# Dividing by the top-4 sum after the output products, and weighing the first unit between two groups' weights

**Profiler page.** One profiled execution on the slowest core, in us unless ns is written; L12 is line 12 of the kernel. 1 busy time (PEld: TensorE's weight loads), 2 busy tenths in 40 slices (PEclk: granted clock), 3 DMA queues, 4 the chain that ended last, 5 costly groups with the idle time before them and its releaser, 6 DMA issues.

```text
span 630.5 us, 9137 instructions
## 1 busy us (share of the span) xinstructions
PE 613.6 (97%) x3440; PEld 514.5 (82%) x3440; DVE 527.1 (84%) x506; ACT 426.9 (68%) x430; POOL 7.7 (1%) x17
## 2 busy tenths in 40 slices
PE   7989999999999999999999999999999999999897
PEld 4758888888878888888888888888888887995564
DVE  6988999999789988888888888888888884675774
ACT  4767888888577677677776677676776772361562
POOL 1000000000000000000000000000000000100000
PEclk9999999999999999999999999999999999999999
DMA  8997999997768999999999999998999995565000
GB/s 314 415 427 300 403 371 380 373 380 295 282 274 339 385 367 372 365 362 361 366 360 372 345 363 370 377 368 336 371 375 357 373 377 210 197 238 214 1 2 26
DMA packets 22928, 201.18 MB, mean 319 GB/s; under 512 B 2805, under 2 KB 3445, under 8 KB 8442
## 3 DMA queue, kind: packets, MB, share of 16 engines
q1 hardware_dynamic: 22906, 200.89, 82.2%
HBM read 200.48 MB, written 0.39 MB: 319 GB/s over the span
## 4 chain that ended last, share of the span: by engine, by line
PE 73%; DVE 9%; ACT 7%; issue 5%; DMA 4%; SPq 1%; POOL 0%; POOLq 0%; DVEq 0%; ACTq 0%
PE ps L1323 20%; PE ps L1324 19%; PE ps L1325 19%; DMA raw<-stream_d 4%; ACT whi L482 3%; DVE wlo L825 3%; PE ps L1631 2%; PE ps L1698 2%; PE ps L1806 2%; DVE wlo L888 1%; PE ps L1821 1%; ACT whi L488 1%; PE ps L1813 1%; DVE yb L1013 1%; DVE eb L990 1%
## 5 line engine op out<-in xcount | busy, mean ns | idle before, releaser
L825 DVE TENSOR_TENSOR wlo<-raw,whi 128x3072 fp32r<-128x3072 f32 (+4 forms) x103 | 333.0, 3234 | 43.0 <-ACT whi L482 42.2
L482 ACT ACTIVATE whi<-raw 128x3072 fp32r<-128x3072 f32 (+3 forms) x103 | 276.3, 2683 | 60.2 <-PE ps L1325 59.1
L1323 PE MATMUL ps<-whi,xTh 128*128 128x512 f32 (+2 forms) x420 | 163.6, 390 | 1.2 <-DVE wlo L825 0.7
L1324 PE MATMUL ps<-wlo,xTh 128*128 128x512 f32 (+2 forms) x420 | 158.4, 377 | 0.0
L1325 PE MATMUL ps<-whi,xTl 128*128 128x512 f32 (+2 forms) x420 | 158.3, 377 | 0.0
L1323 PE MATMUL ps<-whi,oTh 128*128 128x384 f32 x290 | 99.4, 343 | 0.3 <-DVE wlo L888 0.3
L1325 PE MATMUL ps<-whi,oTl 128*128 128x384 f32 x290 | 97.4, 336 | 0.0
L1324 PE MATMUL ps<-wlo,oTh 128*128 128x384 f32 x290 | 97.4, 336 | 0.0
L1323 PEld LDWEIGHTS ps<-whi,xTh 128*128 128x128 f32 x420 | 78.9, 188 | 16.7 <-DVE wlo L825 1.3
L1325 PEld LDWEIGHTS ps<-whi,xTl 128*128 128x128 f32 x420 | 78.7, 187 | 15.9
L1324 PEld LDWEIGHTS ps<-wlo,xTh 128*128 128x128 f32 x420 | 78.9, 188 | 14.1
(11 more groups left out here) (309 smaller groups left out, 592.4 us busy)
## 6 DMA issues: line engine op xcount, KB each, us to landing
raw<-stream_d SPq DMA_DIRECT2D x110, 1536.0 KB, 8.4
raw<-stream_d SPq DMA_DIRECT2D x18, 768.0 KB, 12.5
raw<-stream_d SPq DMA_DIRECT2D x3, 512.0 KB, 5.7
hTs<-rows_d SPq DMA_DIRECT2D x4, 384.0 KB, 10.5
gqm<-rows_d SPq DMA_DIRECT2D x4, 384.0 KB, 11.0
raw<-stream_d SPq DMA_DIRECT2D x1, 1472.5 KB, 5.9
raw<-stream_d SPq DMA_DIRECT2D x1, 1280.0 KB, 7.7
pa<-rows_d SPq DMA_DIRECT2D x3, 384.0 KB, 11.7
```

The costliest lines, as they stand in the source:

```text
L482: nc.scalar.activation(whi[:, k % S, 0:n], raw[:, k % R, 0:n], ACT.Copy).then_inc(hi_ready, 1)
L825: V.tensor_tensor(wlo[:, k % S, 0:n], raw[:, k % R, 0:n], whi[:, k % S, 0:n].bitcast(F32), ALU.subtract).then_inc(lo_ready, 1)
L1323: mm(out, sh, wh, start=first, stop=False, skip_group_check=shared)
L1324: mm(out, sh, wl, start=False, stop=False, skip_group_check=shared)
```

**Old kernel.**

| what | value |
|---|---|
| time, median of 3 | 632.87 us (632.41 to 632.99) |
| profiled execution | 632.26 us, its span 630.5 us |
| TensorE busy | 613.6 us (97%) |
| VectorE busy | 527.1 us (84%) |
| ScalarE busy | 426.9 us (68%) |
| TensorE's granted clock | 1.00 |
| VectorE, weighing (L1304) | 32 of 684 ns |
| ScalarE, GELU of a unit (L800) | 32 of 599 ns |

**Reference program.**

```python
z = jnp.einsum('nd,sdr->nsr', xf, P)              # 8 subspaces, 16 values
scores = jnp.einsum('nsr,smr->nsm', z, C)         # 64 experts in each
topv, topi = jax.lax.top_k(scores, K)             # K = 4
w = jax.nn.softmax(topv, axis=-1)
...
h = jax.nn.gelu(jnp.einsum('nsr,nskrh->nskh', z, W1g) + b1g)
yl = jnp.einsum('nskh,nskhr->nskr', h, W2g) + b2g
comb = jnp.einsum('nskr,nsk->nsr', yl, w)
comb = comb.reshape(xf.shape[0], S * R)
out = jax.nn.gelu(comb @ G1 + g1b) @ G2 + g2b
```

**Patch.** The exponentials of the four scores aren't divided before the weights are formed: the weights stay undivided, and the reciprocal of their sum is spread to 32 columns a subspace on VectorE, transposed by TensorE late in the loop, copied by ScalarE, and multiplied into the product sums by VectorE in place of ScalarE's copy. The subtraction and the exponential of the four top scores come later, the exponential between the GELUs of units 2 and 3. ScalarE copies the first group's weights after one GELU instead of three. VectorE weighs unit 0 before it copies the second group's weights. On TensorE the hidden product of unit 7 moves behind the first two spreadings.

```diff
+        rden, rdenT = gz[:, 0:256], gz[:, 256:512]
...
-            act.wait_ge(top_ready, 1)
-            nc.scalar.activation(t4, t4, ACT.Exp).then_inc(top_exp, 1)
             act.wait_ge(se_ready, 1)
             nc.scalar.activation(se, se, ACT.Exp).then_inc(se_exp, 1)
...
-            for d in range(3):
-                gelu(d, d)
+            gelu(0, 0)
             act.wait_ge(wT_out, 1)
             copy(wTs[:, 0:512], ps[:, 5, :], wT_copied[0])
+            gelu(1, 1)
+            gelu(2, 2)
+            act.wait_ge(top_ready, 1)
+            nc.scalar.activation(t4, t4, ACT.Exp).then_inc(top_exp, 1)
             for u in range(3, UNITS):
                 gelu(u, u % 4)
-            act.wait_ge(Y_out, UNITS)
-            copy(cT, ps[:, 6, 0:256], c_copied)
+            act.wait_ge(rdenT_out, 1)
+            copy(rdenT, ps[:, 0, 0:256], rdenT_copied)
...
-            V.tensor_tensor(t4.rearrange("p (s k) -> p s k", k=4), v3[:, :, 0:4], v3[:, :, 0:1].broadcast_to([P, 8, 4]),
-                            ALU.subtract).then_inc(top_ready, 1)
...
                 if g == 0:
-                    dve.wait_ge(top_exp, 1)
-                    link(V.tensor_reduce(tden, t4.rearrange("p (s k) -> p s k", k=4), AX, ALU.add))
-                    link(V.reciprocal(tden, tden))
                     dve.wait_ge(se_exp, 1)
                 gs = slice(256 * g, 256 * g + 256)
                 link(V.scalar_tensor_tensor(ww[:, gs], taken[:, gs], -3e38, se[:, gs], ALU.is_equal, ALU.mult))
-                link(V.tensor_tensor(by_s(ww[:, gs]), by_s(ww[:, gs]),
-                                     tden[:, 4 * g:4 * g + 4].unsqueeze(2).broadcast_to([P, 4, 64]), ALU.mult))
...
-            dve.wait_ge(wT_out, 2)
-            V.tensor_copy(wTs[:, 512:1024], ps[:, 7, :]).then_inc(wT_copied[1], 1)
...
-            for u in range(UNITS):
+            V.tensor_tensor(t4.rearrange("p (s k) -> p s k", k=4), v3[:, :, 0:4], v3[:, :, 0:1].broadcast_to([P, 8, 4]),
+                            ALU.subtract).then_inc(top_ready, 1)
+            weigh_hidden(0, 0)
+            dve.wait_ge(wT_out, 2)
+            V.tensor_copy(wTs[:, 512:1024], ps[:, 7, :]).then_inc(wT_copied[1], 1)
+            for u in range(1, UNITS):
                 weigh_hidden(u, u % 4)
+                if u == 4:
+                    dve.wait_ge(top_exp, 1)
+                    link(V.tensor_reduce(tden, t4.rearrange("p (s k) -> p s k", k=4), AX, ALU.add))
+                    V.reciprocal(rden.rearrange("p (s r) -> p s r", r=32),
+                                 tden.unsqueeze(2).broadcast_to([P, 8, 32])).then_inc(rden_ready, 1)
+            dve.wait_ge(rdenT_copied, 1)
+            dve.wait_ge(Y_out, UNITS)
+            V.tensor_tensor(cT, ps[:, 6, 0:256], rdenT, ALU.mult).then_inc(c_copied, 1)
...
-                for u in (4 + 2 * g, 5 + 2 * g):
+                for u in ((4,), (5, 6))[g]:
                     pe.wait_ge(gelu_done, u - 3)
                     hidden(u)
...
             spread_weights(0)
             spread_weights(1)
+            pe.wait_ge(gelu_done, 4)
+            hidden(7)
             pe.wait_ge(wT_copied[1], 1)
             spread_weights(2)
...
+                if u == UNITS - 6:
+                    pe.wait_ge(rden_ready, 1)
+                    pe.wait_ge(gelu_done, UNITS - 3)
+                    for g in range(2):
+                        ins = mm(ps[:, 0, g * P:(g + 1) * P], rden[:, g * P:(g + 1) * P], ident[:], start=True, stop=True)
+                    ins.then_inc(rdenT_out, 1)
```

More of the change, by code:

```diff
@@ L310, in build @@
         wcat_ready = sem("wcat_ready")
+        rden_ready = sem("rden_ready")
+        rdenT_out = sem("rdenT_out")
+        rdenT_copied = sem("rdenT_copied")
         wT_out = sem("wT_out")
```

**Outcome.** Change in run time: +0.5%.

The changed kernel took 636.53 us (median of 5, 635.57 to 637.97) against 632.87 us (632.09 to 633.19): slower by 3.66 us, ratio 1.005 with a 95% interval of 1.0028 to 1.0072. The execution profiled took 635.57 us, its span 633.8 us against 630.5 us.

What follows compares the result with a forecast made beforehand. The loop was taken as bound by TensorE at 1.7 us for two units. Later loop start +1.6 us, transposes about 0.15 us and division about 0.05 us made +1.8 us: 634.7 us, 8 times in 10 between 633.6 and 635.8.

Steps and rivals of the forecast that it cites:

- the loop starts later: Last stage: the fourth GELU comes late, so the loop's first spreadings start near 599.6 instead of 597.98 us, +1.6 us.
- the loop itself: Loop of spreadings: bound by TensorE at 1.7 us for two units, it gives nothing back of the late start.
- the end behind the loop: Two transposes before the last spreading add about 0.15 us, the division in place of a 0.38 us copy about 0.05 us.
- two table loads on ScalarE: Small exponential between third and fourth GELU: 1.28 + 0.23 + 1.28 = 2.8 us in which no GELU runs.
- smaller risk: TensorE has long pauses near 594 and 597 us; its granted clock, 1.0 so far, could fall; no size given.
- The earlier weights: VectorE, last stage: second group's weights ready about 1.5 us earlier than the 595.3 us at which TensorE transposes them.
- the case without the two loads: Both functions served without loads: fourth GELU early, VectorE's copy behind the first weighing decides, time about 633.3 us.

**Why the direction was right and the size too small.**

The prediction was 634.7 us, 1.8 us over the kernel before; measured were 636.53 us, 3.66 us over it. Its sum had three terms, and the profiled execution (3.3 us over) has a row for each:

| term | forecast | profiled execution |
|---|---|---|
| the loop starts later | +1.6 us | +1.42 us |
| the loop itself | 0 | +1.48 us |
| the end behind the loop | +0.2 us | +0.42 us |

**The main cause: two table loads on ScalarE, by their own length and, most likely, by the slow clock behind the pause that they make.** Moving the exponential of the four top scores between two GELUs put two loads of 1.28 us and the exponential of 0.23 us in a row, 2.8 us in which no GELU ran; TensorE waited 2.04 us for the fourth GELU. That loads alone can carry such a loss was tried in the unchanged kernel: with one exponential added at that place and nothing else it took 638.61 us instead of 633.35 us (ratio 1.0042 to 1.0099). In the changed kernel the lateness by itself costs 1.1 us: with the exponential put back, the executions at full clock (TensorE's mean granted clock 0.999 or 1.0) took 634.36 us (median of 4), and with the loads left in and 16 small products, which nothing reads, added in TensorE's pause, those at full clock took 635.45 us (median of 4). The prediction named this cause and sized it well: by the chain of this stage it expected the loop's first spreadings near 599.6 us, and they came at 599.40 us against 597.98 us before. But not all of this delay is the loads'. Counted from the stage's first products, the loop began after 9.87 us in the changed kernel, after 8.91 us with the exponential back and the reciprocal narrow, and after 8.39 us in the kernel before: 0.96 us are the loads', 0.52 us the rest of the new order's. The Trainium skill, "ScalarE: Activation LUTs", section "Table sets: the hidden batching unit", gives the rule: group activations by the set that holds their function. The trace agrees: exponential, GELU, exponential, GELU brought three loads, where two exponentials and then the GELUs brought one. The Trainium skill, same page, section "What ACT_TABLE_LOAD costs", gives 1283 ns for a load and about 1380 ns more for a drain. The trace agrees with the load's 1.28 us and not with the drain: the next activation starts 0.02 us after each load ends, so a switch costs 1.3 us here and not 2.7 us.

**The step that failed: that the loop "gives nothing back" and runs at its old pace.** The prediction put the loop at TensorE's 1.70 us for two units, a term of nothing, and named a falling clock only as a smaller risk outside the sum. The loop took 21.98 us instead of 20.50 us, 1.48 us more, nearly half of the loss. In the profiled execution the clock fell: TensorE had paused 1.17 us and 2.04 us, and from 599.6 to 603.1 us the clock was granted at 0.50 (1.2 GHz). It is hardly chance. In no execution of a kernel with the two loads and an unfilled pause did the mean clock stay full: none of 5 of the changed kernel, none of 7 with only the reciprocal made narrow, none of 8 with the loads put into the kernel before. It stayed full in 18 of 43 of the kernel before, in 4 of 10 with the exponential put back and in 4 of 10 with products put into the pause. But a mean clock does not say where the fall lay, and with products in the pause and the narrow reciprocal it was full in none of 6. That this pause brought the fall is read from its place and supported by the counts; it is not proved. The fall stood behind the pause in the profiled execution of the changed kernel and in that with only the reciprocal made narrow, and inside the longer pause of the kernel before with the loads put in. The two profiled executions with products in the pause had lost the clock already some 6 us ahead of it, so they don't tell what the products did for it.

**The missing term: a reciprocal of 256 values a partition.** The prediction had no term for it. It took 1.75 us, against 0.20 us on 8 values a partition followed by a copy of 0.29 us. At full clock it holds one pair of spreadings back by 0.88 us (2.58 us apart instead of 1.70 us). With the exponential back, making it narrow brought the executions at full clock from 634.36 us (before: 632.55 us) to 633.29 us (before: 632.48 us), so 1.0 us. In the changed kernel itself it hides behind the half clock: made narrow alone, its fastest execution was 635.54 us against 635.57 us. The timelines show the overlap. From unit 7's product to the loop's third pair of spreadings the changed kernel took 6.21 us, 6.20 us with the narrow reciprocal, 5.60 us with products in the pause and a full clock, and 4.73 us with that and the narrow reciprocal. So the loop would have lost 0.9 us to the reciprocal even at full clock, and of the 1.5 us only 0.6 us go away with the fall alone.

**The end of the loop was sized at half.** Transposes and division were put at 0.20 us together; they cost 0.42 us (5.50 against 5.08 us, from the last pair of spreadings ahead of the final weighings to the first dense product). The transposes ran as four products of 0.71 us together, not two, ahead of the last spreading, and VectorE waited 0.38 us for that.

**The earlier weights bought nothing.** The prediction expected the second group's weights about 1.5 us earlier, and VectorE did finish them at 593.8 instead of 595.3 us. Yet their transposes came at 595.07 instead of 595.35 us, for they stand behind two hidden products that wait for GELUs, which the new order puts behind the weights' copy. And VectorE copies the transposed weights only after it has weighed unit 0: with the loads and the wide reciprocal undone, TensorE waited 0.98 us for this copy, where it had waited 0.33 us before. What is left of the change then took 633.29 us at full clock against 632.48 us (634.08 against 633.35 us over all executions, ratio 0.9987 to 1.0027, so the remaining 0.8 us is not resolved by the medians of all). The prediction had named this copy, with about 633.3 us, for the case without the two loads. The mechanism was right; that the number was met is partly luck, for it stood 0.4 us above the kernel before, and measured were 0.8 us, with the wide reciprocal gone as well.

**What stays open.** The profiled execution explains 3.3 us. The median is 0.96 us above it, at the same mean clock of 0.997, and where its clock fell was not seen. The executions at 637.5 us and above had a mean clock of 0.994 or 0.995, so they ran about twice as long at the low clock, most likely in a second fall. Such second falls lie also far from the change (from 37.5 to 41 us of the span in the execution profiled with only the reciprocal made narrow). What lets the clock fall in one execution of a kernel and not in the next was not found.

**What to carry to other kernels.**

Before moving an activation, list the functions on ScalarE in the order of the new program: a change between exponential and GELU was a load of 1.28 us here, and a small exponential between two GELUs cost two. Then look at who waits for it: a pause that is added to TensorE has a second price if the clock falls behind it, and it belongs into the sum. And when two costs overlap, removing one can show nothing; undo them together before calling either harmless.

**What the runs showed of the hardware that was not expected.**

- A reciprocal on VectorE is not priced like a copy: 1.75 us for 128x256 and 0.20 us for 128x8, where a copy to 128x256 took 0.29 us. The Trainium skill, "VectorE: DVE Perf Modes", section "First, the fixed hardware budget", says that the reciprocal is an iterative divide with a repeat count of 8. The rows of the two sizes agree with a price that grows with the number of elements.
- The clock can stay granted in full through the pause and fall behind it: in the changed kernel it was 1.00 through the pause of 2.04 us and fell 1.5 us after TensorE had begun to work again, and 0.8 us after it with only the reciprocal made narrow. In the pause of 3.89 us, with the loads put into the kernel before, it fell 1.8 us after the pause had begun.
- The kernel before loses its clock too: 25 of 43 executions had a mean below 0.999 and took up to 637.45 us, where those at full clock took 631.97 to 632.79 us. A difference of a few tenths of a per cent in such a kernel is read better from executions at one clock than from medians of all.
